# Building the token lists of a mixture of experts: from 64 one-hot products on the chip to rows scattered into a table in DRAM

## The edit

The tokens are routed in two groups: the 12 tiles of batches 0 to 2 during batch 2, and the 4 tiles of the last batch during batch 3. Each pair (token number, weight) gets a place in a table in DRAM that has a fixed region of 2048 places for each expert, so that a place is known before the counts of the other groups are. 32 indirect DMAs on GpSimd (24 for the first group, 8 for the second; 128 rows of 8 bytes each) put the pairs there. The table is set to zero at the start. One indirect DMA then gathers 39 rows of 1 KB, one for each tile, and two transposes turn them into the layout that the products left before; the 32 products and the one-hots are gone. The low halves of the weights that GpSimd made, with an extra scaling pass of ScalarE before them, are all made by VectorE; the places of the 16 pieces in the loop are others: none in batch 1, three in batch 2, thirteen in batch 3 (before: three, three, ten).

```diff
+GROUPS = ((0, TT - NT), (TT - NT, TT))
+FULL_ROWS = TT * P
...
-        SPLITS = [(1, s) for s in (3, 4, 5)] + [(2, s) for s in (3, 4, 5)] + [(3, s) for s in (0, 1, 2, 3, 4, 5, 6, 7, 8, 8)]
+        SPLITS = [(2, s) for s in (5, 8, 9)] + [(3, s) for s in (1, 2, 3, 4, 4, 5, 5, 6, 6, 7, 7, 8, 8)]
         assert len(SPLITS) == 2 * E
 
         def split_at(b, s):
             return [g for g, place in enumerate(SPLITS) if place == (b, s)]
 
-        def on_pool(b, s):
-
-            return b == B - 1 and s < SC
-
-
-        INV_MADE = {4: range(0, 8), 5: range(8, SLOTS * TT)}
-        INV_USED = {5: range(0, 8), 6: range(8, 16), 7: range(16, SLOTS * TT)}
+        RANK_BANK = (7, 0)
+        RANK_HALF = 256
...
+            sp.wait_ge(sm("zeros_set"), 1)
+            for h in range(2):
+                sp.dma_start(pair_clear[h].rearrange("p (c r) -> (p c) r", c=2), zeros).then_inc(sm("pairs_clear"), 16)
...
-            def low_experts(b, at):
-                for g in split_at(b, at):
-                    if on_pool(b, at):
-                        low_expert(g)
+            def scatter(g):
+
+                gp.wait_ge(sm("posi_made"), g + 1)
+                if g == 0:
+                    gp.wait_ge(sm("pairs_clear"), 32)
+                for t in range(*GROUPS[g]):
+                    for k in range(SLOTS):
+                        gp.indirect_dma_start(out=pair_dram[:], out_offset=bass.IndirectOffsetOnAxis(ap=posi[:, k, t:t + 1], axis=0),
+                                              in_=pair[:, k, t, :], in_offset=None).then_inc(sm("pairs_out"), 16)
...
                 if b + 2 < B:
                     standard(b + 2)
-                for at in range(STEPS):
-                    low_experts(b, at)
-
+            scatter(0)
+            scatter(1)
+            gp.wait_ge(sm("pairs_out"), 16 * SLOTS * TT)
+            gp.wait_ge(sm("tile_rows"), 1)
+            gp.indirect_dma_start(out=lists[0:ET, :], out_offset=None, in_=pair_lists,
+                                  in_offset=bass.IndirectOffsetOnAxis(ap=trow[0:ET, :], axis=0)).then_inc(sm("lists_in"), 16)
             gp.wait_ge(sm("z_out"), 16 * B)
+            gp.wait_ge(sm("masked"), NT * B)
             gp.wait_ge(sm("tokid_made"), 1)
-            gp.wait_ge(sm("attn_idle"), 1)
...
             def high_expert(g):
                 act.wait_ge(sm("scaled"), 2)
-                pooled = len([h for h in range(g + 1) if on_pool(*SPLITS[h])])
-                scale = scl[:, 1, 0:1]
-                if on_pool(*SPLITS[g]):
-
-                    act.activation(w13_in[:, g + 1], w13_in[:, g + 1], ACT.Identity, scale=scale).then_inc(sm("w_scaled"), 1)
-                    act.wait_ge(sm("w_scaled"), pooled)
-                    scale = 1.0
                 if g:
                     act.wait_ge(sm("w_low"), g)
-                act.activation(w13_v[:, g, :, 0, :], w13_in[:, g + 1], ACT.Identity, scale=scale).then_inc(sm("w_high"), 1)
+                act.activation(w13_v[:, g, :, 0, :], w13_in[:, g + 1], ACT.Identity, scale=scl[:, 1, 0:1]).then_inc(sm("w_high"), 1)
+
+            def exps(g):
+                at = slice(GROUPS[g][0] * E, GROUPS[g][1] * E)
+                act.wait_ge(sm("lg_shifted"), g + 1)
+                act.activation(rt[:, 1, at], rt[:, 0, at], ACT.Exp).then_inc(sm("lg_exp"), 1)
...
+            def route_b(g):
+                dve.wait_ge(sm("lg_exp"), g + 1)
+                link(dve.tensor_reduce(r(8, g), v(1, g), AX.X, ALU.add))
+                link(dve.reciprocal(r(9, g), r(8, g)))
+                link(dve.tensor_tensor(v(0, g), v(1, g), over_e(r(9, g)), ALU.mult))
...
+                first_of(g, 0, r(11, g), 3, 1)
+                dve.tensor_tensor(v(0, g), v(2, g), v(3, g), ALU.add).then_inc(sm("chosen"), 1)
+                link(dve.tensor_tensor(r(8, g), r(10, g), r(11, g), ALU.add))
+                link(dve.reciprocal(r(9, g), r(8, g)))
+                for k in range(SLOTS):
+                    link(dve.tensor_tensor(pair[:, k, slice(*GROUPS[g]), 1], r(10 + k, g), r(9, g), ALU.mult))
+                    link(dve.tensor_copy(pair[:, k, slice(*GROUPS[g]), 0], tok1[:, slice(*GROUPS[g])]))
+                if g == 0:
+                    link(dve.tensor_scalar(e8[:, 5, :], iota_e[:], float(FULL_ROWS), None, ALU.mult))
...
+            def route_c(g):
+
+                t0, t1 = GROUPS[g]
+                n = t1 - t0
+                found = bank(RANK_BANK[g])
+                T, a, b_ = v(1, g), v(4, g), v(5, g)
...
-                prefix["free"] = b_
+                link(dve.tensor_tensor(T, T, over_t(e8[:, 5, :], n), ALU.add))
+                link(dve.tensor_tensor(e8[:, 5, :], e8[:, 5, :], a[:, n - 1, :], ALU.add))
+                dve.tensor_tensor(T, T, found[:, 0:n * E].rearrange("p (t e) -> p t e", e=E), ALU.add).then_inc(sm("ranks_read"), 1)
+                dve.wait_ge(sm("ranks_read"), g + 1)
+                for k in range(SLOTS):
+                    link(dve.tensor_tensor(v(4, g), T, v(2 + k, g), ALU.mult))
+                    link(dve.tensor_reduce(r(POS0 + k, g), v(4, g), AX.X, ALU.add))
+                dve.tensor_copy(posi[:, :, t0:t1], r16[:, POS0:POS0 + SLOTS, t0:t1]).then_inc(sm("posi_made"), 1)
...
-                link(dve.tensor_tensor(e8[:, 4, :], e8[:, src, :], e8[:, 1, :], ALU.subtract))
-                link(dve.tensor_scalar(e8[:, 4, :], e8[:, 4, :], float(P), None, ALU.mult))
+                link(dve.tensor_scalar(e8[:, 4, :], e8[:, 1, :], -1.0, float(TT), ALU.mult, ALU.add))
+                link(dve.scalar_tensor_tensor(e8[:, 0, 0:E - 1], e8[:, src, 0:E - 1], tok1[:, 0:1], e8[:, 4, 0:E - 1], ALU.is_lt, ALU.mult))
+                link(dve.tensor_reduce(r16[:, 9, 0:1], e8[:, 0, 0:E - 1], AX.X, ALU.add))
+                link(dve.tensor_scalar(r16[:, 9, 0:1], r16[:, 9, 0:1], tok1[:, 0:1], -1.0, ALU.add, ALU.add))
+                dve.tensor_scalar(trow[:], r16[:, 9, 0:1], float(E * TT), None, ALU.min).then_inc(sm("tile_rows"), 1)
                 prefix["ends"] = src
...
-            def invert(c):
-
-                s, t = c // TT, c % TT
-                if c >= INV_BUFS:
-                    dve.wait_ge(sm("inv_used"), c - INV_BUFS + 1)
-                if c == 0:
-                    dve.wait_ge(sm("masked"), NT * B)
-                    dve.wait_ge(sm("z_out"), 16 * B)
-                    dve.wait_ge(sm("z_turned"), KC * B)
-                    settle()
-                dve.tensor_scalar(qoh[:, c % INV_BUFS], iota_q, r16[:, Q0 + s, t:t + 1], None, ALU.is_equal).then_inc(sm("inv_made"), 1)
-                dve.scalar_tensor_tensor(joh[:, c % INV_BUFS], iota_j.unsqueeze(1).broadcast_to([P, 2, ET]), r16[:, J0 + s, t:t + 1],
-                                         pair[:, s, :, t:t + 1].broadcast_to([P, 2, ET]), ALU.is_equal, ALU.mult).then_inc(sm("inv_made"), 1)
-
             def place_pairs():
-                dve.wait_ge(sm("inv_used"), SLOTS * TT)
+                dve.wait_ge(sm("lists_turned"), 1)
                 link(dve.tensor_copy(placed[:], bank(INV_T)[:, 0:2 * ET].rearrange("p (a j) -> p a j", a=2)))
 
...
@@ -1155,22 +1147,23 @@
                             mask(b + 1)
                     else:
                         if s == 1:
-                            route_c()
-                        if s == 2:
+                            route_c(1)
                             route_d()
                         if s == 3:
-                            route_e()
-                        for c in INV_MADE.get(s, []):
-                            invert(c)
-                        if s == 5:
                             route_f()
+                    if b == B - 2:
+                        if s == 1:
+                            route_a(0)
+                        if s == 3:
+                            route_b(0)
+                        if s == SC + 1:
+                            route_c(0)
                     if (b, s) == (0, SC + 2):
                         sum_squares(1)
                     if (b, s) == (1, 1):
                         scale(1)
                     for g in split_at(b, s):
-                        if not on_pool(b, s):
-                            low_expert(g)
+                        low_expert(g)
...
                 if chunks[-1] == SC - 1:
                     ins.then_inc(sm("s_down"), 1)
 
-            def invert(c):
-                pe.wait_ge(sm("inv_made"), 2 * c + 2)
-                pe.matmul(bank(INV_T)[:, 0:2 * ET], qoh[:, c % INV_BUFS], joh[:, c % INV_BUFS].rearrange("p a j -> p (a j)"), start=(c == 0), stop=(c == SLOTS * TT - 1)).then_inc(sm("inv_used"), 1)
+            def rank(g):
+                at = slice(GROUPS[g][0] * E, GROUPS[g][1] * E)
+                n = at.stop - at.start
+                found = bank(RANK_BANK[g])
+                pe.wait_ge(sm("chosen"), g + 1)
+                pe.matmul(found[:, 0:n], tri, rt[:, 0, at], start=True, stop=True)
```

(138 more changed lines are left out.)

## The program it belongs to

```python
# x (4, 512, 512), ctx_512 (4, 512, 128); E = 8 experts, K = 2 chosen per token, I = 352
x = x + _L0_xattn_ref(ctx_512, _layernorm(x), Wq, Wk, gamma_raw)   # attention-like mask, top 30% of each row
z = _layernorm(x)
def _moe_forward(z, gate_w, w1, w3, w2, sw1, sw3, sw2):
    logits = z @ gate_w.T
    scores = jax.nn.softmax(logits, axis=-1)
    topk_w, topk_idx = jax.lax.top_k(scores, K)
    topk_w = topk_w / jnp.sum(topk_w, axis=-1, keepdims=True)
    h = jnp.einsum('th,ehi->eti', z, w1)
    g = jnp.einsum('th,ehi->eti', z, w3)
    y_all = jnp.einsum('eti,eih->eth', jax.nn.silu(h) * g, w2)
    y = jnp.sum(y_all[topk_idx, tok] * topk_w[..., None], axis=1)
    shared = jax.nn.silu(z @ sw1) * (z @ sw3) @ sw2
    return y + shared
x = x + _moe_forward(z, ...)
```

## Where the time went without the edit

| | before |
|---|---|
| three runs, median (lowest to highest) | 634.36 us (633.35 to 636.12) |
| the profiled execution's own time | 630.8 us |
| its span | 629.0 us |
| mean granted TensorE clock | 0.944 |
| TensorE (PE) busy | 554.3 us, 88% |
| VectorE (DVE) busy | 328.9 us, 52% |
| ScalarE (ACT) busy | 234.2 us, 37% |
| GpSimd (POOL) busy | 257.0 us, 41% |
| start of the shared expert of the last batch | 269.5 us |
| first up product of the first expert tile | 340.2 us |

### One profiled run, no edit

How to read it: one execution, slowest core, us unless ns; L and a number is a source line. 1 busy time by engine, 2 the same in 40 slices (tenths; PEclk the granted TensorE clock), 3 DMA queues, 4 the chain that set the end, 5 groups by cost and what they waited for, 6 DMA issues and landing times.

```text
span 629.0 us, 9449 instructions
## 1 busy us (share of the span) xinstructions
PE 554.3 (88%) x2707; PEld 304.7 (48%) x2708; DVE 328.9 (52%) x748; ACT 234.2 (37%) x478; POOL 257.0 (41%) x362
## 2 busy tenths in 40 slices
PE   6616777999879999999698999999999999999990
PEld 3604323444343544444353565666566556656650
DVE  2889878657876688569974122223222322222220
ACT  1798843695335743356302121112112211221110
POOL 2546234612484058315304244344444434443422
PEclk9956788999998999999699999999999999999996
DMA  8990200323001210140503444434434443444332
GB/s 285 367 392 6 85 0 5 135 83 134 1 1 67 94 42 0 68 159 1 183 2 133 143 76 78 81 67 77 82 74 69 81 84 67 72 79 83 52 50 33
DMA packets 31115, 56.45 MB, mean 90 GB/s; under 512 B 2280, under 2 KB 12776, under 8 KB 31088
## 3 DMA queue, kind: packets, MB, share of 16 engines
q0 software_dynamic: 8736, 20.45, 18.4%
q1 hardware_dynamic: 20240, 34.62, 15.4%
q10 hardware_dynamic: 2112, 1.05, 0.6%
HBM read 37.24 MB, written 18.87 MB: 89 GB/s over the span
## 4 chain that ended last, share of the span: by engine, by line
PE 63%; DVE 19%; issue 4%; DMA 3%; POOL 3%; ACT 3%; DVEq 0%; POOLq 0%; ACTq 0%
PE ps L1386 22%; PE ps L1403 15%; PE ps L1313 12%; PE ps L1302 5%; PE ps L1325 3%; DMA out<-room,ridx 2%; DVE junk L799 2%; PE ps L1395 2%; PE ps L1235 2%; DVE room L818 2%; DVE top L836 2%; DVE arena L950 1%; ACT room L602 1%; PE ps L1320 1%; DVE room L878 1%
## 5 line engine op out<-in xcount | busy, mean ns | idle before, releaser
L1386 PE MATMUL ps<-w_sb,room 128*128 x936 | 146.0, 312 | 2.7 <-DVE room L1088 2.7
L1302 PE MATMUL ps<-arena 128*128 128x512 f16 x528 | 122.0, 392 | 9.7 <-DVE arena L950 9.0
L1386 PEld LDWEIGHTS ps<-w_sb,room 128*128 128x128 f16 x936 | 91.2, 98 | 68.7 <-issue 24.6
L1403 PE MATMUL ps<-arena,room 128*128 (+1 forms) x234 | 106.8, 593 | 0.0
L715 ACT ACTIVATE room<-ps,scl 128x352 f32<-128x352 f32 x39 | 21.6, 555 | 212.3 <-PE ps L1386 212.3
L1183 DVE SCALAR_TENSOR_TENSOR room<-ps,scl,room 128x352 f32<-128x352 f32 x39 | 22.8, 584 | 132.4 <-ACT room L715 132.4
L1313 PE MATMUL ps<-sw_sb,arena 128*128 128x512 f32 x192 | 90.5, 615 | 0.0
L1302 PEld LDWEIGHTS ps<-arena 128*128 128x128 f16 x528 | 52.3, 100 | 75.6 <-DVE arena L950 11.4
L518 POOL DMA_INDIRECT out<-room,ridx x39 | 62.5, 1603 | 62.8 <-DVE room L1192 62.0
L505 POOL DMA_INDIRECT room<-z_rows,gidx x39 | 40.9, 1049 | 60.1 <-PE ps L1325 57.6
L1192 DVE TENSOR_SCALAR room<-ps,room 128x512 f32<-128x512 f32 x39 | 29.3, 751 | 66.3 <-PE ps L1403 60.4
(11 more groups left out here) (204 smaller groups left out, 712.3 us busy)
## 6 DMA issues: line engine op xcount, KB each, us to landing
w_sb<-in_L_ffn_w SPq DMA_DIRECT2D x16, 704.0 KB, 7.2
arena<-in_x SPq DMA_DIRECT2D x4, 1024.0 KB, 9.1
z_rows<-room SPq DMA_DIRECT2D x4, 1024.0 KB, 4.3
out<-arena SPq DMA_DIRECT2D x4, 1024.0 KB, 4.5
arena<-in_L_ffn_w SPq DMA_DIRECT2D x8, 512.0 KB, 5.2
w_sb<-in_L_ffn_sw SPq DMA_DIRECT2D x2, 1408.0 KB, 9.0
arena<-in_L_ffn_w SPq DMA_DIRECT2D x8, 192.0 KB, 5.7
sw_sb<-in_L_ffn_sw SPq DMA_DIRECT2D x1, 1280.0 KB, 16.1
```

What stands on the lines that cost most here:

```text
L1302: ins = pe.matmul(bank(HG0 + 2 * (c % 2) + a), w, zT[b % 2][:, hz, k, :], start=(k == 0 and hw == hz), stop=(k == KC - 1 and hw == 1))
L1386: ins = pe.matmul(bank(EH + 2 * par + a)[:, 0:FI], zgT[par][:, hz, k, :], w13_v[:, bass.ds(e + E * a, 1), k, hw, :].rearrange("p a i -> p ...
L1403: ins = pe.matmul(bank(EY + par), hgT[par][0:m, c, :], w2_v[0:m, bass.ds(e, 1), c, :].rearrange("p a n -> p (a n)"), start=(c == 0), stop= ...
```

## Timing with the edit

The edit cost 2.1% of the run time.

The changed kernel took 647.44 us (median of four runs, 645.94 to 649.57), the kernel before 633.99 us beside it. The ratio is 1.0206, 95% interval 1.0183 to 1.0228: 13.5 us slower. The forecast was 628 us.

A forecast was written before the change was run, and what follows sets the result against it. Weight halves and lists, not TensorE, were to end last, so up starts at 332.5 instead of 340.2 us: 7.7 us saved, less 1.5 us for added routing, 634.4 - 6.2 = 628 us, range 617 to 640.

The forecast's parts named there:

- The lists arrive at 311 us, TensorE waits some 3 us: Last batch: GpSimd free from 261.5 us, 32 scatters at 1.2 us end about 300, landing and list gather 5 us each.
- The strongest way to the other side: Last batch: scatters at 1.8 us each, lists at 331, up product at about 347, 641 us; slower by over 0.5%: 0.24.
- VectorE's added routing in batch 2 gives back about 1.5 us: Batch 2, VectorE: about 12 us of small steps, less 5 us of halves moved out, cost about 1.5 us.
- TensorE alone could be 18 us earlier: Last batch: without one-hot products (9.8 us), waits on VectorE (6.4 us) and the slow down block, TensorE ends about 322 us.
- The weight halves end at about 332: Last batch, VectorE: thirteen pieces split in turn, 1.47 us ScalarE plus 1.68 us VectorE each, first at about 291 us.
- Behind that nothing changes: After the first expert tile's up product starts (340.2 us before), the rest of the kernel keeps its time.

## Review

### Why the prediction was wrong

The kernel became 13.5 us slower (647.4 for 634.0 us). The main cause is the wait for the lists: the eight urgent scatters of the last batch stood on GpSimd behind 24 that weren't urgent, the lists came at 332.7 us, and TensorE stood still for 19.7 us. With the 24 left out the kernel took 634.6 us, 12.9 us less. The last scatter was then issued 11.5 us earlier, its landing was 6.0 us shorter and the gather of the lists 4.5 us longer, and the lists and the first up product came 13.0 us earlier. The second cause is the routing of the first 12 tiles on VectorE during batch 2: with that left out as well the kernel took 623.4 us, 11.2 us less. This routing by itself cancels what the rest of the change gains against before, 10.6 us; the scatters' 12.9 us are then the loss. (The scatters weren't run without the routing, so their price stands on top of it. The 623.4 us is a bound and no kernel: it leaves out three quarters of the tokens' routing.)

- **"The lists arrive at 311 us, TensorE waits some 3 us": failed.** They arrived at 332.7 us and TensorE stood for 19.7 us. Four terms of that sum were off. The scatters began at 267.5 and not at 261.5 us, since GpSimd waited for the places, which VectorE computed late in batch 2 (6 us). They took 1.48 us each from start to start, 46.0 us for 31 steps, and not 1.2 (9 us): 1.26 is the least, 0.96 busy and 0.30 between, and the eight that started beside a weight step of VectorE took 1.7 to 2.3 us busy. The last landed 16.5 us after its issue and not 5. The gather of the lists took 2.4 us and not 5. The strongest way to the other side, named with 641 us, had the right mechanism (scatters too slow, lists late, weight pieces held behind them); its price for each scatter was too high (1.8 us), its 12 us for landing and gather too low (18.9 measured). Its 641 us lay outside the stated range of 617 to 640, and the kernel took 647.4.

- **The landing was taken from a row with nothing ahead of it.** The forecast used the 5 us of one gather of 128 rows of 2 KB for the last of 32 scatters of 128 rows of 8 bytes. In the kernel with eight scatters the first was counted as landed 5.1 us after its issue, the second 7.3, the third 9.0, the last 10.4. So 5 us is about right for one, and what is missing is that scatters pile up behind each other. The last of them landed 10.0 to 11.3 us after its issue in four kernels, whether 7 or 31 had gone ahead; 16.5 us only where 32 scatters and the 0.7 MB transfers of w2, the experts' down weights, met. Holding w2 back until the lists had arrived gave 4.6 us (642.8 us). The Trainium skill, "DMA: Bandwidth & Descriptors", section "Anatomy of one DMA", gives a fixed cost of about 2.0 us for a DMA issued from GpSimd. The least that a scatter took here, by the count, was 4.8 us, and the measurement decides.

- **"VectorE's added routing in batch 2 gives back about 1.5 us": failed.** It cost 11.2 us. The steps stood at 229.2 to 229.7, 236.8 to 247.8 and 262.4 to 267.2 us, some 16 us and not 12, and the middle part stood on the path. There VectorE made the softmax and choice of the first group, in its order ahead of the fifth hidden chunk, which TensorE's down blocks need, and TensorE's rank products, also ahead of the down blocks, need the choice. TensorE stood for 6.4 us for the choice and 1.0 us for the chunk, its granted clock was 0.74 over 240 to 260 us (1.00 before), and three down blocks took 18.6 us instead of 16.6. The last batch started 6.3 us later although batch 2 had begun 4.8 us earlier: 11.1 us lost in batch 2, and leaving this routing out gave 11.2. Part of the length is GpSimd's: the same step over 128x96 elements took 0.26 us, and 1.23 us while GpSimd added 128x512 tiles (four in 4.95 us, 1.24 each). That agrees with the Trainium skill, "SBUF — State Buffer", section "SBUF: two separate sides", by which the two engines share a port pair that one of them holds for a whole instruction. The rows:

```profile
239.06 0.26 DVE L988 TENSOR_TENSOR room<-room,iota_e 128x96 f32<-128x96 f32 x1
240.51 4.95 POOL L431 TENSOR_TENSOR arena<-arena,room 128x512 f32<-128x512 f32 x4
244.34 1.23 DVE L988 TENSOR_TENSOR room<-room,iota_e 128x96 f32<-128x96 f32 x1
```

- **"TensorE alone could be 18 us earlier": right in kind, and without use.** The products and their one-hots are gone, and with the weight part alone on the kernel before (633.6 us) VectorE's steps beside GpSimd no longer stretched in the last batch. But the other chains end last in every kernel that was run, and the slow first down block (7.41 us), whose 2 us were to go too, came back behind the stop for the lists as 7.89 us.

- **"The weight halves end at about 332": right in length, wrong as a time.** The forecast had the last piece end 62.5 us after the last batch's start at 269.5 us. With eight scatters and the w2 transfers held back, where nothing held the last pieces, it ended at 336.3 us, 61.2 us after a start at 275.1. In the changed kernel the batch starts at 275.8, and four of the 13 pieces stand behind the reading of the lists in VectorE's order; it waited 9.0 us there, and they ended at 353 us, just ahead of the first up product at 354.4. (With the products kept and only the weight part changed, the last piece ended 75 us after the batch's start: the products' steps stand between the pieces.)

- **"Behind that nothing changes": nearly.** The first up product took 5.4 us instead of 3.7, the granted clock being 0.91 from 340 to 360 us; the loop kept its 6.92 us for each tile; the end behind the last tile was 1.6 us longer, for which no run shows a cause.

### What to carry to other kernels

Work that is moved "early" must be laid against what each engine in that stage has to spare: TensorE busy 20 of 20 us with VectorE ahead of it in a chain means that a block of small steps placed there costs its full length, 11 us for 11 us here. An in-order queue makes early work block late work: price the last, urgent pieces with all that is issued ahead of them (eight scatters waited 12 us for 24 that weren't urgent). The same holds for where a wait stands: TensorE stopped for the lists with three of four down blocks still to do, and to put the wait behind them wasn't tried. Take a transfer's landing from a row of the same kind, direction and row size, with as many of its kind ahead of it, and where there is none, give it a range as wide as the nearest row's doubt.

### What the runs showed of the hardware

- An indirect scatter of 128 rows of 8 bytes took GpSimd 0.96 us busy and 0.30 us between two of them, 1.26 us at best, though it moves 1 KB; a gather of 128 rows of 2 KB took 0.98 us busy. So the bytes didn't set this time. The eight of 32 that started beside one of VectorE's 1.68 us steps over 128x1408 elements took 1.7 to 2.3 us.
- Such scatters pile up: of eight issued in a row the first was counted as landed after 5.1 us (4.8 in another kernel), the last after 10.4 (11.3). A gather of 128 rows of 2 KB landed in 3.3 to 5.0 us.
- The scatters slowed the transfers of another queue. From 268 to 330 us the SyncE queue's 2.8 thousand packets (5.3 MB) held 25% of the 16 DMA engines' time in the kernel before, 35% with eight scatters and 68% beside the 32, whose own share was 2.5%. The 512 KB transfers landed after 5.2 us before, and after 10.0 us in the kernel with eight scatters (medians of six).
- A VectorE step over 128x96 elements with two inputs took 0.26 us, and 1.23 us beside GpSimd's additions of 128x512 elements of 1.24 us each.
